# Attention scores in two row tiles of 64 features, and another order of the steps of a layer

**Profile.** One profiled execution on the slowest core, in us unless ns is written; L12 is line 12 of the kernel. 1 busy time (PEld: TensorE's weight loads), 2 busy tenths in 40 slices (PEclk: granted clock), 3 DMA queues, 4 the chain that ended last, 5 costly groups with the idle time before them and its releaser, 6 DMA issues. The chain is left out here.

```text
span 829.9 us, 13572 instructions
## 1 busy us (share of the span) xinstructions
PE 669.1 (81%) x4448; PEld 440.9 (53%) x4448; DVE 646.1 (78%) x1535; ACT 412.6 (50%) x658; POOL 485.8 (59%) x428
## 2 busy tenths in 40 slices
PE   2994877777777753548889999899989999788985
PEld 1441333333333342535677777677757777656764
DVE  4579999999999967466777777577747777777976
ACT  1886555555555506446445555455535555363641
POOL 6113676776766647564666666566656666652222
PEclk9997999999999995788999999999989999998998
DMA  8000000000000000000000000000000000000000
GB/s 313 1 1 0 0 0 0 1 0 0 0 0 0 0 1 0 1 0 1 2 1 21 1 11 14 21 2 10 14 2 21 2 23 2 2 0 1 13 14 26
DMA packets 7017, 10.90 MB, mean 13 GB/s; under 512 B 561, under 2 KB 5297, under 8 KB 6577
## 3 DMA queue, kind: packets, MB, share of 16 engines
q1 hardware_dynamic: 6960, 10.12, 3.7%
HBM read 9.07 MB, written 1.05 MB: 12 GB/s over the span
## 5 line engine op out<-in xcount | busy, mean ns | idle before, releaser
L535 POOL TENSOR_TENSOR arena<-arena 128x1024 f32<-128x1024 f32 x64 | 151.1, 2362 | 73.1 <-DVE arena L925 66.6
L925 DVE TENSOR_TENSOR_SCAN arena<-arena,psum 128x1024 f32<-128x1024 f32 x64 | 142.9, 2269 | 0.0
L684 ACT ACTIVATE arena<-arena 128x510 f32<-128x510 f32 x128 | 85.1, 713 | 100.4 <-DVE arena L925 97.5
L1232 PE MATMUL psum<-arena,Cs 128*128 128x512 f32 x256 | 120.5, 593 | 2.4 <-POOL arena L535 2.4
L475 POOL TENSOR_TENSOR ve<-mv,eps 128x4 f32<-128x4 f32 x52 | 11.3, 216 | 165.3 <-DVE mv L839 165.3
L1219 PE MATMUL psum<-arena,Sel 128*128 128x512 bf16 x192 | 54.6, 396 | 58.6 <-DVE arena L925 51.6
L582 POOL TENSOR_TENSOR arena<-arena,mhalf 128x32 f32<-128x32 f32 x16 | 86.8, 5428 | 2.0 <-DVE arena L1048 2.0
L755 ACT ACTIVATE arena<-arena,Cs 128x512 f32<-128x512 f32 x96 | 62.2, 713 | 48.0 <-POOL arena L577 48.0
L1154 PE MATMUL psum<-Cs,arena 128*128 128x128 f32 x240 | 39.9, 293 | 49.0 <-ACT arena L698 25.2
L1219 PEld LDWEIGHTS psum<-arena,Sel 128*128 (+1 forms) x192 | 17.7, 99 | 112.9 <-issue 65.1
L1161 PE MATMUL psum<-Wl,arena 128*128 128x128 f32 x512 | 72.3, 293 | 5.9 <-ACT arena L782 4.3
(11 more groups left out here) (163 smaller groups left out, 1386.3 us busy)
## 6 DMA issues: line engine op xcount, KB each, us to landing
Wl<-wl SPq DMA_DIRECT2D x4, 384.0 KB, 3.1
Wa<-wa SPq DMA_DIRECT2D x1, 1251.0 KB, 7.5
Wd<-wd SPq DMA_DIRECT2D x1, 1100.0 KB, 11.8
X<-x SPq DMA_DIRECT2D x4, 256.0 KB, 8.0
Sel<-sel SPq DMA_DIRECT2D x1, 1024.0 KB, 10.1
Wl<-wl SPq DMA_DIRECT2D x4, 256.0 KB, 2.7
out<-X SPq DMA_DIRECT2D x4, 256.0 KB, 2.3
Wl<-wl SPq DMA_DIRECT2D x4, 192.0 KB, 2.3
```

The lines of the kernel that those rows point to most:

```text
L535: pool.tensor_tensor(Hc[:, h], Hs[:, r, h], Crows[:, r], ALU.mult).then_inc(hc_ready, 1)
L684: ins = act.activation(Da[:, h, group(e)].rearrange(seq, s=S)[:, :, 1:], Dt[:, h, group(g)].rearrange(seq, s=S)[:, :, 1:], ACT.Exp, scale= ...
L925: dve.tensor_tensor_scan(Hs[:, r, h], Da[:, h], pair_rows[h], 0.0, ALU.mult, ALU.add).then_inc(scanned, 1)
L1232: ins = pe.matmul(bank[h], ident, Hc[:, h, group(e)], start=False, stop=False, skip_group_check=True)
```

**Starting point.**

| what | value |
|---|---|
| time, median of 3 runs | 834.06 us (832.64 to 834.48) |
| profiled execution, its own time | 831.71 us |
| its span in the trace | 829.9 us |
| TensorE busy | 669.1 us (81%) |
| VectorE busy | 646.1 us (78%) |
| GpSimd busy | 485.8 us (59%) |
| ScalarE busy | 412.6 us (50%) |
| granted TensorE clock, mean | 0.949 |

**Task.**

```python
L, D, F, H = (4, 128, 256, 8)
DH = D // H                                   # 16 features per head
def _retention(x, Wq, Wk, Wv, Wg, Wo, gn_s, gn_b, Dm, cos, sin):
    Q = (x @ Wq).reshape(B, S, H, DH)
    K = (x @ Wk).reshape(B, S, H, DH)
    V = (x @ Wv).reshape(B, S, H, DH)
    Q = _rotate(Q, cos, sin)
    K = _rotate(K, cos, -sin)
    att = jnp.einsum('bnhd,bmhd->bhnm', Q, K) * Dm     # Dm: decay, zero above the diagonal
    Y = jnp.einsum('bhnm,bmhd->bnhd', att, V)
    ...                                                # normalised by head
    G = jax.nn.swish(x @ Wg)
    return G * Y @ Wo
for i in range(L):
    Yr = _retention(_layer_norm(X, ln_scale, ln_bias), Wq[i], ...) + X
    X = jax.nn.gelu(_layer_norm(Yr, ln_scale, ln_bias) @ W1[i]) @ W2[i] + Yr
```

**Patch.** The features are split in two halves of 64 rows, four heads each. For each chunk two products are made, each over its own 64 rows: half `t` of the keys with half `t` of the queries, written to bank 2 + `t`. The queries now stand twice in `Qp` instead of four times, masked to the first or second pair of heads within each half of 64 rows. A group has two score steps instead of four, one for each sequence (four chunks); each fills both banks, and TensorE waits before it until all earlier masks are done. VectorE still makes four masks of 512 elements a row per group, two per step. `SCHEDULE` has new times for all steps, which gives another order.

```diff
-CS, CS_W = offsets(..., ("pair", PAIR),
+CS, CS_W = offsets(..., ("pair", 2),
...
-PER_LAYER_SCALAR = G * (1 + (PARITY - 1) + (PAIR - 1))
+PER_LAYER_SCALAR = G * (1 + (PARITY - 1) + 1)
...
-    c[:, CS["pair"]] = k[:, None] // (2 * DH) == np.arange(PAIR)
+    c[:, CS["pair"]] = k[:, None] // (2 * DH) % 2 == np.arange(2)
...
 SCHEDULE = (
-    (0.292, "stats1", 0), (0.531, "norm1", 0), (0.641, "turn1", 0), (0.845, "rotate", 0), (0.931, "spread", 0),
-    (1.158, "spread", 1), (1.301, "keys", 0), (1.474, "scores", 0), (1.522, "values", 0), (1.601, "scores", 1),
-    (1.655, "gate", 0), (1.693, "scores", 2), (1.771, "states", 0), (1.831, "scores", 3), (1.937, "mix", 0),
-    (1.933, "gather", 0), (2.152, "heads", 0), (2.360, "square", 0), (2.578, "var", 0), (2.970, "unit", 0),
-    (3.180, "scale", 0), (3.323, "out_turn", 0), (3.494, "out", 0), (3.533, "stats2", 0), (3.645, "norm2", 0),
-    (3.843, "ffn_turn", 0), (4.043, "ffn_up", 0), (4.211, "ffn_down", 0),)
+    (0.231, "stats1", 0), (0.503, "norm1", 0), (0.590, "turn1", 0), (0.832, "rotate", 0), (1.116, "spread", 0),
+    (1.157, "spread", 1), (1.202, "keys", 0), (1.351, "scores", 0), (1.499, "values", 0), (1.138, "gate", 0),
+    (1.554, "scores", 1), (1.808, "states", 0), (1.942, "mix", 0), (2.041, "gather", 0), (2.086, "heads", 0),
+    (2.472, "square", 0), (2.538, "var", 0), (2.840, "unit", 0), (3.185, "scale", 0), (3.316, "out_turn", 0),
+    (3.412, "out", 0), (3.508, "stats2", 0), (3.814, "norm2", 0), (3.900, "ffn_turn", 0), (4.080, "ffn_up", 0),
+    (4.190, "ffn_down", 0),)
...
-        Qp = take(2 * CHUNKS * PAIR * CHUNK).rearrange("p (c n) -> p c n", n=PAIR * CHUNK)
+        Qp = take(2 * CHUNKS * 2 * CHUNK).rearrange("p (c n) -> p c n", n=2 * CHUNK)
...
-                        count = (PARITY, PAIR)[part]
+                        count = (PARITY, 2)[part]
...
-                        dve.wait_ge(*scores.at(layer, g, part + 1))
-                        if part == 0:
-                            dve.wait_ge(*added.at(layer, g - 1))
-                        by_query = "p (c q) -> p c q"
-                        mask = Cs[:, CS["causal"]].unsqueeze(1).broadcast_to((P, 2 * PAIR, CHUNK))
-                        att = Att[:, 2 * part:2 * part + 2, :].rearrange("p c n -> p (c n)").rearrange(by_query, q=CHUNK)
-                        dve.tensor_tensor(att, bank[2 + part % 2].rearrange(by_query, q=CHUNK), mask, ALU.mult).then_inc(masked.sem, 1)
+                        by_query = "p (c j q) -> p c j q"
+                        mask = Cs[:, CS["causal"]].unsqueeze(1).unsqueeze(1).broadcast_to((P, SEQ_CHUNKS, 2, CHUNK))
+                        for t in range(2):
+                            dve.wait_ge(*scores.at(layer, g, 2 * part + t + 1))
+                            if part == t == 0:
+                                dve.wait_ge(*added.at(layer, g - 1))
+                            att = Att[:, SEQ_CHUNKS * part:SEQ_CHUNKS * (part + 1), 2 * CHUNK * t:2 * CHUNK * (t + 1)]
+                            dve.tensor_tensor(att.rearrange("p c (j q) -> p c j q", q=CHUNK),
+                                              bank[2 + t].rearrange(by_query, j=2, q=CHUNK), mask, ALU.mult).then_inc(masked.sem, 1)
...
-                        pe.wait_ge(*masked.at(layer, g, part - 1))
-                        for c in range(2):
-                            i = chunk0 + 2 * part + c
-                            ins = pe.matmul(bank[2 + part % 2][:, c * 256:(c + 1) * 256], Ka[:, i, :], Qp[:, i, :], start=True, stop=True)
-                        ins.then_inc(scores.sem, 1)
+                        pe.wait_ge(*masked.at(layer, g, 2 * part))
+                        for c in range(SEQ_CHUNKS):
+                            i = chunk0 + SEQ_CHUNKS * part + c
+                            for t in range(2):
+                                rows = slice(64 * t, 64 * (t + 1))
+                                ins = pe.matmul(bank[2 + t][:, tile(c)], Ka[rows, i, :], Qp[rows, i, :], start=True, stop=True)
+                                if c == SEQ_CHUNKS - 1:
+                                    ins.then_inc(scores.sem, 1)
```

More of the change, by code:

```diff
@@ L74 @@
 WL, WL_W = offsets(("qk", 4 * P), ("v", P), ("g", P), ("wo", P), ("gn", 2 * P), ("w1", 2 * P), ("w2", 2 * P))
-CS, CS_W = offsets(("ident", P), ("causal", CHUNK), ("same_head", P), ("parity", PARITY), ("pair", PAIR),
+CS, CS_W = offsets(("ident", P), ("causal", CHUNK), ("same_head", P), ("parity", PARITY), ("pair", 2),
                    ("tq", 2 * S), ("tk", 2 * S), ("rank", EXPERTS))
 PER_LAYER_VECTOR = 2 * G * (3 * GT - 1) + 3 * G
-PER_LAYER_SCALAR = G * (1 + (PARITY - 1) + (PAIR - 1))
+PER_LAYER_SCALAR = G * (1 + (PARITY - 1) + 1)
 PER_LAYER_POOL = 2 * G + 2 * G
```

**Forecast.** The prediction took TensorE as the limit of the layers (282.0 of 300 us busy). Scores falling from 55.9 to 26.5 us save 29.4; with a third given back, 834 - 19 = 815 us, range 800 to 831 in 8 cases of 10.

**Effect.** The edit saved 1.2% of the run time.

The kernel takes 823.65 us (median of 4 runs, 817.69 to 826.71) against 833.9 us before (median of 4 runs): ratio 0.9875, 95% interval 0.9844 to 0.9905. It is faster by 10.2 us, about half of what was forecast.

The account below looks back on a forecast made before the run.

Parts of the forecast that it names:

- TensorE bound the layers: Steady stretch of the layers: TensorE is the limit, busy 282.0 of 300 us, against VectorE 216.6 and ScalarE 145.5.
- the tiles overlap: Scores on TensorE: two half-array passes of 128 columns run side by side, a pair costing about 125 ns instead of 264.
- The strongest way to the other side: Scores: row tiles run one after the other (250 ns, no gain) and score steps stall; 846 us, chance of slower 0.13.
- the saving of a pair of passes: Scores on TensorE: a pair of 128-column half passes costs about 125 ns in place of 264 for one 256-column pass.
- the sum of 29.4 us: TensorE time the stretch loses if the halves overlap: scores go from 55.9 to 26.5 us over 212 passes.
- two stalls of 0.75 us: In the slower case, the two score steps of 16 groups stall about 0.75 us each on undoubled banks, counted as 16.
- what is given back: Across engines: chains of handovers start to show with TensorE at 253 of 300 us, returning a third of the gain.
- ScalarE's part: Query copies ahead of the scores: two masked copies instead of four, 2 x 0.713 us less per group on ScalarE.
- the undoubled banks: Second score step waits for both masks, 1.37 us, about covered by the values and output projection placed between.

**Why the prediction was right, and too large.**

**The main cause.** Splitting the scores in two row tiles took 1.38 us per group of 512 tokens from TensorE, but a group in the steady pace became only 0.48 us shorter (20.87 to 20.39 us), and the whole kernel 10.2 us faster (833.9 to 823.65), because a closed path through VectorE took over as the limit. VectorE works without a gap from the first masks of a group to the evictions of the rotation, and TensorE's rotation waits for those evictions: it grew from 3.44 to 4.75 us. Halving the masks' columns (half of the masked scores left out, 1.06 us a group less for VectorE) brought the time to 813.41 us, 10.2 us less, while the same edit in the kernel before gave 832.12 us, against 831.82 without it. That pair shows it: after the change VectorE's row sets the pace, and before it did not. Before, TensorE was busy 95.32 of 100 us in the middle of the layers, with no wait above 0.33 us in a steady group. With half masks the rotation still took 4.03 us, so VectorE's row holds it there too.

**Right: TensorE bound the layers, and the tiles overlap.** Inside a score step a pair of halves starts every 112 ns, its two halves 7 ns apart. A pass of 128 columns over all 128 rows takes the same 112 ns, and the pass of 256 columns that the pair replaces 216 ns: 1.9 times as fast. Over a whole step, with what is lost at its ends, a pair takes 136 ns in place of 218, 1.6 times as fast. The strongest way to the other side, row tiles one after the other and stalls at the score steps (846 us), did not happen. The Trainium skill, TensorEngine Tiling (Array Packing), section Theoretical Speedup, gives up to 2 times for a small dimension of at most 64; the trace stays below that.

**Wrong in size: the saving of a pair of passes.** The forecast took 264 ns for a pass of 256 columns from its group's busy time (55.9 us / 212) and 125 ns for a pair of halves, which made 139 ns saved, 2.2 us per group. The distance of starts gives 218 and 136 ns, 82 ns saved, 1.3 us per group. In the busy column a step of a few passes carries the modelled end of its last pass, which the next step overlaps: 1.03 us long, but the next step starts after 0.87. An omission pulled the other way: the sum of 29.4 us counts the 212 passes that fall between 430 and 730 us, but the layers begin earlier (their first rotation is evicted at 374.8 us) and have 256. At its own price that is 35.6 us; the tiles took about 22 (16 groups of 1.38). The price of the strongest other way was added up wrongly too: two stalls of 0.75 us in each of 16 groups are 24 us, not 16.

**Right in kind, too small: what is given back.** The forecast gave back a third of the gain to handovers across engines, a share that no row set. About two thirds were given back: of 1.38 us a group kept 0.48. The rotation gave back 1.31; a wait of TensorE for ScalarE's gelu that went away returned 0.49. That the time still fell between 800 and 831 us is in part luck: the forecast named neither VectorE's row nor the wait of the rotation, and its errors in size pulled in different directions. Which wait shows is not the cause: with the states' evictions put ahead of the second pair of masks on VectorE the wait for the states' bank vanished, the rotation's last pass waited for its own first eviction instead, and the time stayed at 823.28 us. The Trainium skill, TensorEngine Tiling (Array Packing), section PSUM Bottleneck, says that tiling speeds up TensorE but not the eviction of its banks. The trace agrees: the masks still take 0.685 us each.

**Missed: ScalarE's part.** The two copies of the queries that fell away were an aside in the forecast, named but given no share of the sum. With four copies put back and all else as after, the kernel took 832.66 us, against 831.82 for the kernel before timed beside it: the first score step then waits 0.6 us a group for them and the whole gain is gone. ScalarE is busy only 40 to 45% of that stretch in the kernel after; it is the place on the path that counts.

**Half right: the undoubled banks.** The forecast had the second score step wait for both masks of the first, about covered by the two steps that the new order puts between. It does not wait: the masks end at 572.53 us in the profile and TensorE comes to the step at 573.22, behind the output projection and the values. The cost of filling both banks in one step appears elsewhere: two masks in a row on VectorE ahead of the layer norm that TensorE needs next. With the tiles in the old order TensorE waited 0.9 us a group for that norm and the kernel took 836.81 us, slower than before. The new order with full products and their four copies took 844.47 us. So neither the tiles nor the order gain alone; the order starts the scores early, which only the two copies allow, and in it TensorE's wait for that norm is seen only twice in the whole stretch of 300 us.

**Open.** What the order gains apart from VectorE's row was not taken apart step by step, nor was an order tried that shortens the row without leaving work out. With the rotation back at 3.44 us a group would take about 19.1 us (20.39 - 1.31, an estimate); no run reached that.

**What to carry to other kernels.**

When the busiest engine is relieved, find the next closed path before forecasting: follow one period from a step back to itself across the engines, and add up the row of the engine that evicts its results. Price a matmul by the distance of starts in the timeline over its whole step, not by its group's busy time. To see whether an engine with 75% busy limits, shorten its work both in the kernel before and in the kernel after: here the same cut gave nothing and 10 us.

**What the runs showed of the hardware that was not expected.**

A multiplication on VectorE with both operands in SBUF (the scaling of the head-normalised values) took 1.75 us in the new order, and 0.68 us in the old. In the new order it starts while GpSimd adds two SBUF tensors. From the timeline after:

```profile
582.07 2.95 POOL L577 TENSOR_TENSOR arena<-arena 128x512 f32<-128x512 f32 x2
582.14 1.75 DVE L1055 TENSOR_TENSOR arena<-arena 128x512 f32<-128x512 f32 x1 [0.35 <-POOL arena L582]
```

The additional 1.07 us are a little less than one of GpSimd's additions (1.27 us in the kernel before, beside a VectorE operation that reads a bank), as if VectorE had stood until the first was done. In the kernel before the two meet the other way round. VectorE starts first and keeps its 0.68 us, and GpSimd's addition takes 0.38 more:

```profile
564.79 0.68 DVE L1053 TENSOR_TENSOR arena<-arena 128x512 f32<-128x512 f32 x1
564.95 1.65 POOL L577 TENSOR_TENSOR arena<-arena 128x512 f32<-128x512 f32 x1 [0.27 <-DVE arena L1009]
```

The Trainium skill, SBUF — State Buffer, section SBUF: two separate sides, says that a VectorE operation with two SBUF inputs and a GpSimd operation that reads SBUF exclude each other for a whole instruction; these rows agree, in both orders, though no run here took it apart. It should cost nothing in this place, since VectorE idles 2.8 us behind it, waiting for TensorE.
